# Low parts of gate/up weights on VectorE, later fold products, and attention weights spread over gate/up blocks 9 to 12

## The chip, the cores and the metric

The kernel runs on all 8 cores of one Trainium2 chip, with no traffic between them. Each core has TensorE (PE, matrix products), VectorE (DVE), ScalarE (ACT), GpSimd (POOL) and SyncE (SP, which here only issues DMAs). The metric is the device time of the slowest of the 8 cores, in microseconds (us). Every core runs the same program on other data: cores 0 to 3 share one row of the batch, cores 4 to 7 the other.

## The reference

The input x has 2 rows of 1024 tokens, 256 wide. Three residual layers follow one another, and each normalizes its own input:

```python
x = x + 0.5 * _L0_ffn_ref(_layernorm(x, axis=-1), ...)
x = x + _L0_attn_ref(_layernorm(x, axis=-1), Wq, Wk, Wv, Wo)
x = x + 0.5 * _L0_ffn_ref(_layernorm(x, axis=-1), ...)

# _L0_ffn_ref: a Hadamard transform, a gated product 1024 wide, a transform, a product back
x = fwht(x * SU_ug) / SCALE
x_up = x @ W_up.T * (Wscale_ug[:INTER] * SCALE)
x_gate = x @ W_gate.T * (Wscale_ug[INTER:] * SCALE)
x = jax.nn.silu(x_gate) * x_up
x = fwht(x * SU_dp) / SCALE
x = x @ W_down.T * (Wscale_dp * SCALE)

# _L0_attn_ref: 16 heads of 128, causal, with ALiBi
q = (resid_pre @ Wq.T).reshape(b, s, H, DH)
k = (resid_pre @ Wk.T).reshape(b, s, H, DH)
v = (resid_pre @ Wv.T).reshape(b, s, H, DH)
scores = jnp.einsum('bqhd,bkhd->bhqk', q, k) / math.sqrt(DH)
scores = jnp.clip(scores, -1024.0, 1024.0) + _alibi_mask(H, s, s)[None]
z = jnp.einsum('bhqk,bkhd->bqhd', softmax(scores), v)
out = jnp.einsum('bqhd,ohd->bqo', z, Wo.reshape(d, H, DH))
```

## The kernel before, in words

**Products in two parts.** Every large product runs on numbers that are split into a high part (a copy rounded to the type `fp32r`) and a low part (the number minus its high part). `mm3` (lines 68 to 70) makes of one product three matmuls: high by high, high by low, low by high. So nearly every operand passes through two engines first: ScalarE copies it (high), and VectorE or GpSimd subtracts (low).

**The first layer** runs on all 1024 tokens of the row, in two groups of 512. For each group 8 blocks of 128 of the 1024 inner columns are taken; they are numbered through, gate/up blocks 0 to 7 for the first group and 8 to 15 for the second. A gate/up block n is 12 matmuls (`pe_up_gate`): 6 into a gate bank, 6 into an up bank of PSUM, two banks of each kind in turn. ScalarE then takes the silu of the gate bank (`act_silu`, L566), VectorE multiplies it with the up bank (`dve_hid`, L573), ScalarE copies the high part of the result (L581), VectorE subtracts the low part (L586). The up bank comes free for block n+2 when L573 of block n is done. A down block n is 12 matmuls 256 wide that multiply this result by the folded down weights.

**Weights of the first layer.** The gate/up weights arrive as 8 pieces `raw_ug`. Of each piece ScalarE makes the high part (L1115) and GpSimd the low part (L847, the step `ug_split`); gate/up block n waits for piece n. The down weights are folded with the second Hadamard transform: VectorE does two levels of butterflies over `raw_dn` and `sum_dn` (`dn_sum`, 8 pieces, L1250), a third level (`dn_pair`, 8 pieces, L1256), then TensorE one product for each of four pairs of blocks (`dn_fold`, L1035), VectorE scales its bank (`fold_scale`, L1265), ScalarE copies the high part (`fold_hi`, L1122), VectorE subtracts the low part (`fold_lo`, L1271). The banks of folds 0 and 1 are those in which the down blocks add up, so down block 0 waits for `fold_lo` of both. The banks of folds 2 and 3 are those of the next layernorm transpose, which waits for all four.

**Attention weights.** 32 pieces of 256 KB (q, k, v, o by pair of heads) come through a ring of three buffers `w_raw`. ScalarE makes the high part (L1145), GpSimd the low part (L860), and SyncE issues the load of piece n+3 when the low part of piece n is done. The first three loads are issued at the step `first_weights`, behind a 2 MB store of the folded down weights.

**Order.** `schedule()` (lines 87 to 345) writes one list of steps. Each engine walks through that list and issues its own share of every step, in that order, so that a step's place in the list is its place in the queue of every engine that takes part. An instruction that waits holds up all that is behind it on its engine.

Of the kernel before, what the change touches and what calls it, by code (L numbers as in the profile page):

```python
# [86 lines left out]
def schedule():  # L87
# [54 lines left out]
    add("dn_fold", 1)
    gate_up(5, [("fold_lo", 0)])
    add("fold_scale", 1)
    add("fold_hi", 1)
# [457 lines left out]
def build(nc, x, ug, dn, vecs, ws_dp, wq, wk, wv, wo, c_ident, c_had, c_bias, out):  # L603
    spill = nc.dram_tensor("w_dn_spill", [P, 2 * JC * D], F32).ap()
    whole = ExitStack()
    with whole:
# [179 lines left out]
        def _(sp):  # L786
# [319 lines left out]
        def _(act):  # L1106
# [80 lines left out]
            for kind, *a in SCHEDULE:  # L1187
# [4 lines left out]
                elif kind == "ug_split":  # L1192
# [308 lines left out]
```

## Time and profile before

| | |
|---|---|
| time, median of 3 runs | 331.65 us (318.61, 331.65, 332.29) |
| time of the profiled execution | 317.64 us |
| its span on the slowest core | 315.8 us (cores: 312.9 to 315.8 us) |
| TensorE busy | 294.8 us, 93% of the span |
| VectorE, ScalarE, GpSimd busy | 60%, 45%, 29% |
| granted TensorE clock, mean | 0.972 to 0.978 by core |

The span runs from the first to the last instruction of a core. The clock is a share of TensorE's full 2.4 GHz; 0.50 is its lower level, 1.2 GHz. A busy TensorE at the lower level does half the work. The list of waits tells how long an engine stood still before an instruction, and which engine's work released it.

### The profile page before, as it was taken

The page shows a single profiled execution, that of the slowest core. Times are in us where ns is not written, and L with a number is a line of the kernel's source. Part 1 is how long each engine was busy: PE and PEld are TensorE (multiplying, and loading weights), DVE is VectorE, ACT ScalarE, POOL GpSimd, SP SyncE. Part 2 cuts the span into 40 slices and gives each one's busy share as a digit, 9 for nine tenths or more (in the row PEclk, how much of TensorE's full clock was granted, in tenths as well). Part 3 has the DMA queues.
Part 4 walks back from the last instruction along what each step waited for, and adds up shares of the span by engine and source line. Part 5 has one row for each costly group of instructions (what it writes and reads, how often), then busy time and mean ns, then how long its engine had stood idle before and what let it go on. Part 6 is the DMA issues. An engine that isn't in the chain of part 4 may idle for free.

```text
span 315.8 us, 4853 instructions; the slowest of 8 cores (312.9 to 315.8 us)
## 1 busy us (share of the span) xinstructions
PE 294.8 (93%) x1806; PEld 258.5 (82%) x1806; DVE 190.3 (60%) x449; ACT 143.3 (45%) x291; POOL 91.9 (29%) x95
## 2 busy tenths in 40 slices
PE   8993999999669999997999999999999999998996
PEld 3871789888468978996988989889987899896896
DVE  4899488674122487588755757736765487416343
ACT  3634342334433326647744465624575345313441
POOL 2534001010740031835604761103547034001000
PEclk9997899999967999999999999999999999999999
DMA  6940000920260000212202320000356000000000
GB/s 186 303 144 0 2 2 31 290 63 2 50 147 4 0 17 3 66 66 53 83 3 66 102 70 31 2 0 2 100 191 210 1 3 0 2 0 0 2 0 33
DMA packets 8182, 18.40 MB, mean 58 GB/s; under 512 B 1120, under 2 KB 2016, under 8 KB 7776
## 3 DMA queue, kind: packets, MB, share of 16 engines
q1 hardware_dynamic: 7728, 17.96, 18.6%
q8 instruction: 14, 0.23, 0.3%
q10 hardware_dynamic: 432, 0.14, 0.2%
q14 instruction: 8, 0.07, 0.1%
HBM read 15.48 MB, written 2.36 MB: 56 GB/s over the span
## 4 chain that ended last, share of the span: by engine, by line
PE 79%; DVE 10%; ACT 3%; issue 3%; POOL 2%; DMA 1%; POOLq 0%; DVEq 0%; ACTq 0%
PE bank L68 23%; PE bank L70 22%; PE bank L69 22%; PE bank L925 5%; PE bank L1015 2%; PE bank L528 2%; PE bank L1035 1%; DMA w_raw<-in_wo 1%; POOL w_split L860 1%; DVE raw_dn L1250 1%; DVE ffn_hid L573 1%; DVE p_t L1334 1%; DVE prob L1321 1%; DVE sum_dn L1250 1%; ACT ffn_hid_t L581 1%
## 5 line engine op out<-in xcount | busy, mean ns | idle before, releaser
L866 POOL TENSOR_SCALAR prob<-prob,inv_sum 128x128 f32<-128x128 f32 (+7 forms) x32 | 24.0, 750 | 87.0 <-DVE inv_sum L1416 86.9
L860 POOL TENSOR_TENSOR w_split<-w_raw,w_split 128x512 fp32r<-128x512 f32 x32 | 40.8, 1289 | 22.4 <-ACT w_split L1145 22.4
L68 PE MATMUL bank<-ffn_y_t,w_ug 128*128 128x512 f32 (+1 forms) x100 | 37.8, 378 | 0.1
L69 PE MATMUL bank<-ffn_y_t,w_ug 128*128 128x512 f32 (+1 forms) x100 | 36.0, 360 | 0.0
L70 PE MATMUL bank<-ffn_y_t,w_ug 128*128 128x512 f32 (+1 forms) x100 | 35.9, 359 | 0.0
L68 PE MATMUL bank<-keys,q_abs 128*128 128x512 f32 (+3 forms) x96 | 33.4, 348 | 0.9 <-DVE minus_max L1321 0.9
L573 DVE SCALAR_TENSOR_TENSOR ffn_hid<-bank,vec,ffn_silu 128x512 f32<-128x512 f32 (+1 forms) x24 | 15.8, 659 | 30.5 <-PE bank L70 17.2
L68 PE MATMUL bank<-p_t,value 128*128 128x512 f32 (+1 forms) x96 | 33.4, 348 | 0.5 <-DVE p_t L1334 0.3
L70 PE MATMUL bank<-p_t,value 128*128 128x512 f32 (+1 forms) x96 | 33.3, 347 | 0.0
L69 PE MATMUL bank<-p_t,value 128*128 128x512 f32 (+1 forms) x96 | 33.2, 346 | 0.0
L70 PE MATMUL bank<-keys,q_abs 128*128 128x512 f32 (+3 forms) x96 | 32.9, 342 | 0.0
L69 PE MATMUL bank<-keys,q_abs 128*128 128x512 f32 (+3 forms) x96 | 32.8, 342 | 0.0
L1342 DVE TENSOR_TENSOR mixed<-bank,mixed 128x512 fp32r<-128x512 f32 x16 | 11.0, 690 | 33.3 <-ACT mixed L1184 33.3
L1176 ACT ACTIVATE p_t<-bank 128x512 fp32r<-128x512 f32 (+3 forms) x48 | 21.7, 490 | 19.7 <-PE bank L925 19.6
L1163 ACT ACTIVATE prob<-prob,minus_max 128x128 f32<-128x128 f32 (+7 forms) x32 | 24.7, 773 | 10.3 <-DVE minus_max L1321 10.1
L1334 DVE TENSOR_TENSOR p_t<-bank,p_t 128x512 fp32r<-128x512 f32 (+3 forms) x48 | 25.0, 551 | 3.4 <-ACT p_t L1176 3.4
L1304 DVE TENSOR_SCALAR bank<-bank 128x512 f32<-128x512 f32 (+3 forms) x48 | 25.8, 554 | 1.5 <-PE bank L70 1.3
L1145 ACT ACTIVATE w_split<-w_raw 128x512 fp32r<-128x512 f32 x32 | 19.2, 627 | 14.7 <-DMA w_raw<-in_wk 6.3
L444 POOL TENSOR_TENSOR ln_rstd<-ln_var,minus_half 128x2 f32<-128x2 f32 (+1 forms) x10 | 7.1, 712 | 61.3 <-DVE ln_var L437 61.3
L68 PEld LDWEIGHTS bank<-ffn_y_t,w_ug 128*128 128x128 f32 x100 | 19.7, 197 | 4.2 <-issue 0.8
L581 ACT ACTIVATE ffn_hid_t<-ffn_hid 128x512 fp32r<-128x512 f32 (+1 forms) x20 | 10.9, 546 | 26.8 <-DVE ffn_hid L573 26.8
L925 PE MATMUL bank<-ident,prob 128*128 128x128 f32 x144 | 21.1, 274 | 1.6 <-DVE p_t L1334 1.4
(121 smaller groups left out, 765.9 us busy)
## 6 DMA issues: line engine op xcount, KB each, us to landing
raw_ug<-in_ug SPq DMA_DIRECT2D x8, 256.0 KB, 10.5
w_dn_spill<-q_abs SPq DMA_DIRECT2D x1, 2048.0 KB, 9.6
w_raw<-in_wq SPq DMA_DIRECT2D x8, 256.0 KB, 2.9
w_raw<-in_wk SPq DMA_DIRECT2D x8, 256.0 KB, 2.6
w_raw<-in_wv SPq DMA_DIRECT2D x8, 256.0 KB, 2.7
w_raw<-in_wo SPq DMA_DIRECT2D x8, 256.0 KB, 2.7
q_abs<-w_dn_spill SPq DMA_DIRECT2D x1, 2048.0 KB, 9.0
xs<-in_x SPq DMA_DIRECT2D x4, 256.0 KB, 7.3
```

Source lines behind the costliest of these rows:

```text
L68: nc.tensor.matmul(out, lhs[HI], rhs[HI], start=start, stop=False, **kw)
L69: nc.tensor.matmul(out, lhs[HI], rhs[LO], start=False, stop=False, **kw)
L70: return nc.tensor.matmul(out, lhs[LO], rhs[HI], start=False, stop=stop, **kw)
L573: nc.vector.scalar_tensor_tensor(self.hid[:, n % 2, :], self.up_ps[n % 2][:, 0:self.tokens], self.vec[:, j:j + 1], self.silu[:, n % 2, :], ...
L860: nc.gpsimd.tensor_tensor(split(*a, LO), w_raw[:, n % RAW, :], split(*a, HI).bitcast(F32), ALU.subtract).then_inc(w_lo, 1)
L866: nc.gpsimd.tensor_scalar(row, row, inv_sum[:, u % KT:u % KT + 1], 1.0, ALU.mult, ALU.mult)\
L925: last = nc.tensor.transpose(turn_bank(k)[:, i * P:(i + 1) * P], prob[:, u % PROBS, t * P:(t + 1) * P], ident[:, :])
L1145: nc.scalar.activation(split(kind, pair, HI), w_raw[:, n % RAW, :], ACT.Copy).then_inc(w_hi, 1)
L1163: nc.scalar.activation(row, row, ACT.Exp, scale=-1.0, bias=minus_max[:, g:g + 1], accum_out=row_sum[:, g:g + 1]).then_inc(exp_done, 1)
L1176: nc.scalar.activation(turned_place(u, n, HI), turn_bank(k)[:, 0:cols] .rearrange("p (t q) -> p t q", q=P), ACT.Copy).then_inc(t_hi, 1)
L1304: nc.vector.tensor_scalar(ps, ps, CLIP, -CLIP, ALU.min, ALU.max).then_inc(clip_done, 1)
L1334: nc.vector.tensor_tensor(turned_place(u, n, LO), turn_bank(k)[:, 0:cols] .rearrange("p (t q) -> p t q", q=P), turned_place(u, n, HI).bitc ...
```

## The change

It edits the list of steps and the place of one kind of subtraction.

- The low parts of gate/up pieces 2 to 7 move from GpSimd to VectorE (step `ug_lo`); pieces 0 and 1 stay on GpSimd. The high parts (step `ug_hi`) stay on ScalarE. In blocks 0 to 3 the high part of piece n+4 now stands between the block's silu and its high copy, where it stood behind the block before.
- The eight `dn_sum` pieces are spread: three before block 0 (four before), then one for each of blocks 0 to 4, where two were placed with each of blocks 0 and 1. The `dn_pair` pieces and the fold products follow one to three blocks later: fold 0 behind gate/up block 6 (before: ahead of block 4), fold 1 behind block 7 (before: ahead of block 5), fold 2 behind down block 1, fold 3 behind down block 2.
- Attention weight pieces q0, k0 and q1 are split behind gate/up blocks 9, 10 and 11. Before, all six first pieces stood together behind block 12; now k1, v0 and o0 are left there.

```diff
+WEIGHTS_FIRST = [("q", 0), ("k", 0), ("q", 1), ("k", 1), ("v", 0), ("o", 0)]
@@ schedule()
-    for piece in range(4):
+    add("ug_hi", 2)
+    add("ug_lo", 2)
+    for piece in (0, 1, 2):
         add("dn_sum", piece)
-    for j in (2, 3):
-        add("ug_split", j)
-    for n in (0, 1):
-        gate_up(n, [("dn_sum", 4 + 2 * n)])
-        add("dn_sum", 5 + 2 * n)
-        add("ug_split", 4 + n)
-    for n in (2, 3):
-        gate_up(n, [("dn_pair", n - 2, 0)])
-        add("dn_pair", n - 2, 1)
-        add("ug_split", 4 + n)
+    add("ug_hi", 3)
+    for n in range(5):
+        gate_up(n, [("ug_lo", n + 3), ("ug_hi", n + 4)] if n < 4 else [("ug_lo", n + 3)])
+        add("dn_sum", n + 3)
+    gate_up(5, [("dn_pair", 0, 0), ("dn_pair", 0, 1)])
+    add("dn_pair", 1, 0)
+    add("dn_pair", 1, 1)
+    add("up_gate", 6)
     add("dn_fold", 0)
-    gate_up(4, [("fold_scale", 0)])
+    add("fold_scale", 0)
+    add("hid_split", 6)
     add("fold_hi", 0)
+    add("fold_lo", 0)
+    add("up_gate", 7)
+    add("dn_fold", 1)
+    add("fold_scale", 1)
+    add("hid_split", 7)
+    add("fold_hi", 1)
     add("dn_pair", 2, 0)
...
+    add("fold_lo", 1)
     add("dn_pair", 2, 1)
-    gate_up(6, [("fold_lo", 1)])
+    for n in range(2):
+        add("down", n, None)
     add("ln1_stats", 2)
...
     for n in range(JC, JC + LEAD):
         gate_up(n)
+        if n > JC:
+            add("weight", *WEIGHTS_FIRST[n - JC - 1])
...
-        if n == JC:
-            for w in (("q", 0), ("k", 0), ("q", 1), ("k", 1)):
-                add("weight", *w)
-            for w in (("v", 0), ("o", 0)):
+            for w in WEIGHTS_FIRST[3:]:
                 add("weight", *w)
@@ vector engine
+                elif kind == "ug_lo":
+                    dve.wait_ge(ug_hi, a[0] + 1)
+                    ug_lo_part(nc.vector, a[0]).then_inc(dve_ug_lo, 1)
@@ tensor engine, up_gate
-                        pe.wait_ge(ug_lo, a[0] + 1)
+                        pe.wait_ge(*((ug_lo, a[0] + 1) if a[0] < 2 else (dve_ug_lo, a[0] - 1)))
```

The queue of VectorE from gate/up block 0 to block 2, before. `sum_dn<-raw_dn` 128x4x128 and `raw_dn<-sum_dn` are `dn_sum` pieces, `ffn_hid` is L573 of a block, `ffn_hid_t` its low part:

```order
L1250 TENSOR_TENSOR sum_dn<-raw_dn 128x4x128 x4
L573 SCALAR_TENSOR_TENSOR ffn_hid<-bank,vec,ffn_silu 128x512
L1250 TENSOR_TENSOR raw_dn<-sum_dn 128x2x2x128
L586 TENSOR_TENSOR ffn_hid_t<-ffn_hid,ffn_hid_t 128x512
L1250 TENSOR_TENSOR raw_dn<-sum_dn 128x2x2x128
L573 SCALAR_TENSOR_TENSOR ffn_hid<-bank,vec,ffn_silu 128x512
L1250 TENSOR_TENSOR raw_dn<-sum_dn 128x2x2x128
L586 TENSOR_TENSOR ffn_hid_t<-ffn_hid,ffn_hid_t 128x512
L1250 TENSOR_TENSOR raw_dn<-sum_dn 128x2x2x128
L573 SCALAR_TENSOR_TENSOR ffn_hid<-bank,vec,ffn_silu 128x512
```

The same stretch of the same queue in the changed kernel (`w_ug<-raw_ug` is the low part of a gate/up piece):

```order
L848 TENSOR_TENSOR w_ug<-raw_ug,w_ug 128x512 [waits ug_hi]
L1261 TENSOR_TENSOR sum_dn<-raw_dn 128x4x128 [waits dn_in]
L1261 TENSOR_TENSOR sum_dn<-raw_dn 128x4x128 x2
L579 SCALAR_TENSOR_TENSOR ffn_hid<-bank,vec,ffn_silu 128x512 [waits ffn1_up_done,ffn1_silu_done]
L848 TENSOR_TENSOR w_ug<-raw_ug,w_ug 128x512 [waits ug_hi]
L592 TENSOR_TENSOR ffn_hid_t<-ffn_hid,ffn_hid_t 128x512 [waits ffn1_hi_done]
L1261 TENSOR_TENSOR sum_dn<-raw_dn 128x4x128
L579 SCALAR_TENSOR_TENSOR ffn_hid<-bank,vec,ffn_silu 128x512 [waits ffn1_up_done,ffn1_silu_done]
L848 TENSOR_TENSOR w_ug<-raw_ug,w_ug 128x512 [waits ug_hi]
L592 TENSOR_TENSOR ffn_hid_t<-ffn_hid,ffn_hid_t 128x512 [waits ffn1_hi_done]
L1261 TENSOR_TENSOR raw_dn<-sum_dn 128x2x2x128 [waits dn_summed]
```

Between the L573 of two blocks stand three further operations in both kernels; one of the two `dn_sum` pieces has given its place to a gate/up low part.

The queue of VectorE around fold 1 in the changed kernel, from L573 of block 7 (L579 there) to the second `dn_pair` piece of fold 2. `bank<-bank,ws_rows` is `fold_scale` 1, `q_abs<-bank,vec,q_abs` is `fold_lo` 1:

```order
L579 SCALAR_TENSOR_TENSOR ffn_hid<-bank,vec,ffn_silu 128x512 [waits ffn1_up_done,ffn1_silu_done]
L1276 TENSOR_TENSOR bank<-bank,ws_rows 128x512 [waits fold_ps]
L592 TENSOR_TENSOR q_abs<-ffn_hid,q_abs 128x512 [waits ffn1_hi_done]
L1267 TENSOR_TENSOR sum_dn<-raw_dn 128x256
L1282 SCALAR_TENSOR_TENSOR q_abs<-bank,vec,q_abs 128x256 [waits fold_hi]
L1282 SCALAR_TENSOR_TENSOR q_abs<-bank,vec,q_abs 128x256
L1267 TENSOR_TENSOR sum_dn<-raw_dn 128x256
```

In the kernel before, `fold_lo` 1 stood behind L573 of block 6, with a whole gate/up block of TensorE still ahead of down block 0.

The queue of ScalarE from the silu of gate/up block 11 on, before:

```order
L566 ACTIVATE ffn_silu<-bank,vec 128x512
L581 ACTIVATE ffn_hid_t<-ffn_hid 128x512
L566 ACTIVATE ffn_silu<-bank,vec 128x512
L581 ACTIVATE ffn_hid_t<-ffn_hid 128x512
L474 ACTIVATE keys<-bank 128x512 x2
L1210 ACTIVATE value<-y 128x1024
L1145 ACTIVATE w_split<-w_raw 128x512 x6
L566 ACTIVATE ffn_silu<-bank,vec 128x512
```

And in the changed kernel:

```order
L572 ACTIVATE ffn_silu<-bank,vec 128x512
L587 ACTIVATE ffn_hid_t<-ffn_hid 128x512
L1156 ACTIVATE w_split<-w_raw 128x512
L572 ACTIVATE ffn_silu<-bank,vec 128x512
L587 ACTIVATE ffn_hid_t<-ffn_hid 128x512
L480 ACTIVATE keys<-bank 128x512 x2
L1221 ACTIVATE value<-y 128x1024
L1156 ACTIVATE w_split<-w_raw 128x512 x3
L572 ACTIVATE ffn_silu<-bank,vec 128x512
```

Three of the six high copies ahead of the silu of block 13 (the last row of each) have moved up, one behind each of blocks 9 to 11; their GpSimd halves and the loads that follow them move with them.

## Rows read from the trace of the kernel before

**Rows 1.** The page: span, and the busy share of TensorE.

```profile
span 315.8 us, 4853 instructions; the slowest of 8 cores (312.9 to 315.8 us)
PE 294.8 (93%) x1806; PEld 258.5 (82%) x1806; DVE 190.3 (60%) x449; ACT 143.3 (45%) x291; POOL 91.9 (29%) x95
```

**Rows 2.** Busy time by stretch: PE, PEld, DVE, ACT, POOL, granted PE clock, DMA share, GB/s.

```profile
24.20:29.10 4.90, 0.03 (x2) 0.02 (x1) 4.54 (x6) 1.76 (x4) 2.08 (x2) 0.83 0.00 0
29.10:34.00 4.90, 4.90 (x10) 3.18 (x11) 3.05 (x4) 1.40 (x3) 1.28 (x1) 0.50 0.01 3
37.00:44.00 7.00, 7.00 (x31) 5.63 (x31) 4.66 (x9) 3.45 (x7) 0.00 (x0) 1.00 0.00 1
46.00:49.00 3.00, 3.00 (x27) 3.00 (x27) 2.56 (x8) 0.63 (x1) 0.69 (x1) 1.00 0.00 0
94.60:99.20 4.60, 4.60 (x20) 3.97 (x21) 0.99 (x3) 0.94 (x3) 0.00 (x0) 0.63 0.02 8
```

**Rows 3.** Timeline of TensorE, first layer: start us, us, what, [idle before <-releaser].

```profile
15.56 0.40 PE L68 MATMUL bank<-ffn_y_t,w_ug 128*128 128x512 f32 x1
...
29.08 2.07 PE L1035 MATMUL bank<-sum_dn,raw_had 128*128 128x512 f32 x2 [4.87 <-DVE sum_dn L1256]
...
35.25 1.02 PE L1035 MATMUL bank<-sum_dn,raw_had 128*128 128x512 f32 x2
...
36.34 0.39 PE L69 MATMUL bank<-ffn_y_t,w_ug 128*128 128x512 f32 x1
...
54.84 1.03 PE L465 MATMUL bank<-ident,y 128*128 128x128 f32 x8
...
60.95 0.50 PE L68 MATMUL bank<-ffn_y_t,w_ug 128*128 128x512 f32 x1
```

**Rows 4.** Timeline of VectorE in gate/up blocks 0 to 2.

```profile
19.41 0.69 DVE L586 TENSOR_TENSOR ffn_hid_t<-ffn_hid,ffn_hid_t 128x512 fp32r<-128x512 f32 x1
20.02 1.80 DVE L1250 TENSOR_TENSOR raw_dn<-sum_dn 128x512 f32<-128x512 f32 x1
21.74 0.74 DVE L573 SCALAR_TENSOR_TENSOR ffn_hid<-bank,vec,ffn_silu 128x512 f32<-128x512 f32 x1
22.41 0.68 DVE L1250 TENSOR_TENSOR raw_dn<-sum_dn 128x512 f32<-128x512 f32 x1
```

**Rows 5.** Timeline of GpSimd in the same stretch.

```profile
19.98 1.29 POOL L847 TENSOR_TENSOR w_ug<-raw_ug,w_ug 128x512 fp32r<-128x512 f32 x1 [3.07 <-ACT w_ug L1115]
```

**Rows 6.** Timeline of VectorE, `fold_scale` 1 and `fold_lo` 1.

```profile
41.23 0.69 DVE L1265 TENSOR_TENSOR bank<-bank,ws_rows 128x512 f32<-128x512 f32 x1
...
44.08 0.86 DVE L1271 SCALAR_TENSOR_TENSOR q_abs<-bank,vec,q_abs 128x256 fp32r<-128x256 f32 x2
```

**Rows 7.** Timeline of ScalarE, `fold_hi` 1.

```profile
41.96 0.84 ACT L1122 ACTIVATE q_abs<-bank,vec 128x256 fp32r<-128x256 f32 x2 [1.37 <-DVE bank L1265]
```

**Rows 8.** Timeline of TensorE between gate/up blocks 13 and 14.

```profile
81.30 0.39 PE L70 MATMUL bank<-ffn_y_t,w_ug 128*128 128x512 f32 x1
83.84 0.30 PE L68 MATMUL bank<-keys,w_split 128*128 128x128 f32 x1 [2.15 <-issue]
...
94.56 0.30 PE L68 MATMUL bank<-q_t,w_split 128*128 128x128 f32 x1 [2.81 <-DVE q_t L1291]
...
100.34 0.22 PE L68 MATMUL bank<-q_t,w_split 128*128 128x128 f32 x1
```

**Rows 9.** Timeline of ScalarE in that stretch.

```profile
79.94 1.67 ACT L1145 ACTIVATE w_split<-w_raw 128x512 fp32r<-128x512 f32 x3
...
90.70 0.63 ACT L1145 ACTIVATE w_split<-w_raw 128x512 fp32r<-128x512 f32 x1 [2.35 <-DMA w_raw<-in_wo]
```

**Rows 10.** Timeline of GpSimd in that stretch.

```profile
82.48 3.71 POOL L860 TENSOR_TENSOR w_split<-w_raw,w_split 128x512 fp32r<-128x512 f32 x3
```

**Rows 11.** Timeline of VectorE in that stretch.

```profile
91.94 0.75 DVE L573 SCALAR_TENSOR_TENSOR ffn_hid<-bank,vec,ffn_silu 128x512 f32<-128x512 f32 x1 [11.89 <-ACT ffn_silu L566]
```

**Rows 12.** DMA issues from 49 to 70 us: KB each, median us from issue to landing.

```profile
w_raw<-in_wq SPq DMA_DIRECT2D x2, 256.0 KB, 9.3
```

More of the change, by code:

```diff
@@ L125, in schedule @@
     add("consts")
-    for piece in range(4):
+    add("ug_hi", 2)
+    add("ug_lo", 2)
+    for piece in (0, 1, 2):
         add("dn_sum", piece)
-    for j in (2, 3):
-        add("ug_split", j)
-    for n in (0, 1):
-        gate_up(n, [("dn_sum", 4 + 2 * n)])
-        add("dn_sum", 5 + 2 * n)
-        add("ug_split", 4 + n)
-    for n in (2, 3):
-        gate_up(n, [("dn_pair", n - 2, 0)])
-        add("dn_pair", n - 2, 1)
-        add("ug_split", 4 + n)
+    add("ug_hi", 3)
[6 more added lines that the diff above has]
+    add("up_gate", 6)
     add("dn_fold", 0)
-    gate_up(4, [("fold_scale", 0)])
+    add("fold_scale", 0)
+    add("hid_split", 6)
     add("fold_hi", 0)
+    add("fold_lo", 0)
[4 more added lines that the diff above has]
+    add("fold_hi", 1)
     add("dn_pair", 2, 0)
[L142 to L145, printed above, removed]
+    add("fold_lo", 1)
     add("dn_pair", 2, 1)
-    gate_up(6, [("fold_lo", 1)])
+    for n in range(2):
+        add("down", n, None)
     add("ln1_stats", 2)
-    gate_up(7, [("dn_pair", 3, 0)])
-    add("dn_pair", 3, 1)
     add("dn_fold", 2)
@@ L153, in schedule @@
     add("fold_hi", 2)
+    add("dn_pair", 3, 0)
+    add("dn_pair", 3, 1)
     add("ln1_stats", 3)
     add("fold_lo", 2)
-    for n in range(3):
-        add("down", n, None)
+    add("down", 2, None)
     add("dn_fold", 3)
+    add("ln1_apply", 2)
     add("fold_scale", 3)
     add("fold_hi", 3)
-    for part in (2, 3):
-        add("ln1_apply", part)
+    add("ln1_apply", 3)
     add("fold_lo", 3)
@@ L672, in build @@
         ug_hi, ug_lo, had_set = sem("ug_hi"), sem("ug_lo"), sem("had_set")
+        dve_ug_lo = sem("dve_ug_lo")
         dn_summed, ws_in = sem("dn_summed"), sem("ws_in")
@@ L817, in _ @@
                     sp.wait_ge(fold_lo, len(FOLDS))
-                    sp.wait_ge(ug_lo, JC)
+                    sp.wait_ge(ug_lo, 2)
+                    sp.wait_ge(dve_ug_lo, JC - 2)
                     for n in range(RAW):
@@ L837, in _, with ug_lo_part @@
             sp.wait_ge(spilled, 16)
+        def ug_lo_part(engine, j):
+            return engine.tensor_tensor(ug_place(j, LO), raw_ug[:, j, :], ug_place(j, HI).bitcast(F32), ALU.subtract)
         @block.gpsimd
@@ L846, in _ @@
                     pool.wait_ge(ug_hi, n + 1)
-                    nc.gpsimd.tensor_tensor(ug_place(n, LO), raw_ug[:, n, :], ug_place(n, HI).bitcast(F32),
-                                            ALU.subtract).then_inc(ug_lo, 1)
+                    ug_lo_part(nc.gpsimd, n).then_inc(ug_lo, 1)
                 elif kind in ("ln1_stats", "ln2_stats", "ln3_stats"):
@@ L1129, in weight @@
                     act.wait_ge(fold_lo, len(FOLDS))
-                    act.wait_ge(ug_lo, JC)
+                    act.wait_ge(ug_lo, 2)
+                    act.wait_ge(dve_ug_lo, JC - 2)
                 slot = weight_slot(kind, pair)
@@ L1191, in _ @@
                         nc.scalar.activation(had[:, n, :], raw_had[:, :], ACT.Copy, scale=scale).then_inc(had_set, 1)
-                elif kind == "ug_split":
+                elif kind in ("ug_split", "ug_hi"):
                     ug_split(*a)
```

## The prediction

> **What bounds the kernel now.** The page comes first: TensorE is busy 93% of the span [rows 1], so only what keeps TensorE still, or at its lower clock, is worth anything. TensorE's waits and timeline then show three waits over 2 us: 4.87 us ahead of fold 0 [rows 3], 2.15 us ahead of the q products and 2.81 us ahead of the next ones [rows 8]. Busy time by stretch gives the clock: after the first wait 0.50 for 4.9 us, after the last one 0.63 over 4.6 us [rows 2]. The change touches just these two places; the rest of the span is dense work that it doesn't touch.
>
> Place A, gate/up blocks 0 to 4. In the wait, VectorE is busy 4.54 of 4.90 us [rows 2]: TensorE waits for VectorE's butterflies. The timeline says why VectorE is late. The same `dn_sum` operation takes 0.68 us alone and 1.80 us when it starts beside a GpSimd low part of 1.29 us [rows 4, 5], and one per block does. A block costs VectorE 0.67 (L573, start to next start) + 0.61 (L586) + 0.68 + 1.80 = 3.76 us. TensorE needs 2.80: in 7.00 us it starts 30 matmuls 512 wide (31 rows less one running already), 0.233 us each, 12 to a block [rows 2].
>
> Place B, between gate/up blocks 13 and 14. L573 of block 13 waits 11.89 us for its silu [rows 11]. That silu stands in ScalarE's queue behind six weight copies; three start at 79.94 us, but the last only at 90.70, after a wait for its load [rows 9]. The ring of three buffers lets each later load go out only when GpSimd has finished an earlier piece, and GpSimd's three first ones take 3.71 us from 82.48 on [rows 10].
>
> **The change, part by part: place A.** I follow TensorE from the start of gate/up block 1 (15.56) to that of block 8 (60.95), 45.39 us now [rows 3]. A fold product costs 0.86 us (35.25 to 36.34 holds it and one matmul, 1.09 - 0.233) [rows 3]; a down block 1.44 us (27 rows in 3.00 us, less two already running, is 0.12 us each, times 12) [rows 2].
>
> VectorE's new block: L573 0.67, L586 0.61, one gate/up low part and one `dn_sum`. The trace has no such low part on VectorE; the bounds are 0.61 us, the subtraction L586 with the same shape and types, and 1.80, the slowest of this size [rows 4]. I take 0.61, because GpSimd is idle in this stretch after the change. Sum 0.67 + 0.61 + 0.61 + 0.68 = 2.57 us, under TensorE's 2.80, so TensorE sets the pace: blocks 1 to 7 take 19.6 us and fold 0 0.86, to 36.02. The six added waits of VectorE for a high part cost nothing: the copy is issued behind the silu of the same block, about 0.6 us, while L573 waits for the up products. SP's waits on the new counter are met 20 us early.
>
> Fold 1 is then issued at 36.02 and there is nothing to put behind it: down block 0 needs `fold_lo` 1. That chain is 1.02 us product [rows 3], 0.73 from `fold_scale` to `fold_hi` [rows 6, 7], 0.84 `fold_hi` [rows 7], 0.86 `fold_lo` [rows 6] and some 0.1 of signals, so down 0 starts at 39.6. TensorE is free from 36.9: **a new wait of 2.7 us**. From there six downs (8.64), folds 2 and 3 (1.72), and the piece from the layernorm transpose to block 8, 6.11 us (54.84 to 60.95) [rows 3]. `fold_lo` 3, which that transpose waits for, comes at about the same moment; I add 0.2. Block 8 starts at 39.6 + 8.64 + 1.72 + 6.11 + 0.2 = 56.3. Gain 4.7 us at full clock.
>
> Now the clock. The first wait was followed by a low stretch: 29.08 to 35.25 is 6.17 us for a fold and 12 matmuls, 3.66 at full clock, so 2.5 us lost in 4.9 us of low clock, 0.5 per us [rows 2, 3]. The wait of 2.81 us gave (1 - 0.63) x 2 x 4.6 = 3.4 us of low clock [rows 2, 8]. The new wait is nearest to that one: 3.4 x 0.5 = 1.7 us lost; bounds 0 and 2.5. **Place A gains 4.7 - 1.7 = 3.0 us.**
>
> **Place B.** From the last matmul of block 13 (81.30 + 0.23 = 81.5) to the product behind block 14 (100.34) are 18.8 us [rows 8]. In it lie 36 matmuls 128 wide, one down and one gate/up block; at 0.12 us even for the narrow ones 4.32 + 1.44 + 2.80 = 8.6 us. So 10.2 us are waits and low clock. After the change q0, k0 and q1 are split and the next three loads issued one to three blocks earlier, at 2.80 us a block. ScalarE has three copies left, which took 1.67 us together [rows 9], and reaches the silu of block 13 at about 81.6, when its bank is ready. The q products find both their weights.
>
> What is late next: GpSimd still does three weight pieces from 82.5 to 86.2 [rows 10], and L586 of block 13 falls into them; the q low parts stand behind it and the following products wait for those. By the 1.80 us of rows 4 it can be held for what is left of one GpSimd operation, 0 to 1.24 us, of which a down block hides the first 0.8; I take 0.4 us. The three moved pieces meet VectorE in blocks 9 to 11, where it has only L573 and L586: 1.28 + 1.24 = 2.5 us, under 2.80, so nothing. **Place B gains 9.8 us.**
>
> The row shows a `dn_sum` of 0.68 us stretched to 1.80 beside 1.29 us of GpSimd [rows 4, 5]. The Trainium skill has the rule behind it (SBUF — State Buffer, "Who interferes with whom"): a VectorE instruction with two SBUF inputs and a GpSimd one that reads SBUF exclude each other for a whole instruction, whoever starts first. By that rule the trace agrees at place A (1.80 is near 1.29 + 0.6); it speaks against the other half of the change, three GpSimd pieces put beside L586, and by it the sum would be higher by at most 3 x 1.24 us, were nothing there hidden.
>
> The moved loads: the first three take 9.3 us to land behind the 2 MB store [rows 12]. They go out at `fold_lo` 3, about 51, and ScalarE wants the first behind block 9, near 65: 4 to 5 us to spare.
>
> **Sum.** 3.0 + 9.8 = 12.8 us. The profiled execution took 317.64 us; 317.64 - 12.8 = **304.8 us**. That execution lies 14.0 us below the median shown, 331.65, and 1 us below the lowest of the three, 318.61. The sum is for an execution like the profiled one.
>
> **The rivals.**
> 1. No low clock after the new wait: 303.1 us. For it: the 2.15 us wait was followed by products at full clock. Against: that clock fell after the next short pause, and the other two long waits both led to a low stretch.
> 2. More is left over: a low stretch of 4.9 us or a second one, L586 of block 13 held by GpSimd for more than one operation (the rule above works here, up to 2.4 us), a fold chain with longer signals. 306 to 308 us.
> 3. The change doesn't do what it says at A: `dn_sum` is slow of itself and not from GpSimd. A block then costs VectorE 0.67 + 0.61 + 0.61 + 1.80 = 3.69 us, five blocks lose 0.9 each, 4.5 us: 309.3; with the new low parts as slow too, 10 us: 315. Against it: 0.68 and 1.80 are one operation with one shape [rows 4].
> 4. Slower: the clock. Fold 1 right ahead of down 0 leaves a wait that was not there, and if TensorE then stays at 1.2 GHz through the downs and gate/up blocks 8 to 13 (37 us of work at full clock), each us costs at least 6.17 / 3.66 - 1 = 0.69 more: 26 us lost, 304.8 - 1.7 + 26 = 329 us. It decides against the change from 21 us of such work on. Against it: both low stretches of rows 2 ended within 5 us of dense work.
>
> **How the numbers follow.** The forecast has 0.52, rival 1 0.15, rival 2 0.23, rival 3 0.07 (a third of it at 315), rival 4 0.03. A difference under 2% (6.4 us) counts as no change. Faster by over 2%, under 311.2: 0.52 + 0.15 + 0.23 + two thirds of 0.07, less a little for what I don't see in rival 2, 0.92. Within 2% 0.06, slower 0.02. For an execution like the profiled one the range is 302 to 308. The three runs shown spread by 13.7 us for one kernel, with two of them near the top; a figure taken from such runs can lie that much higher, so the range goes up to 304.8 + 13.7 = 318.5, and down to 301.5 for the cores' own spread.
>
> **What would show it.** Block 4 of gate/up starts near 24 us with no wait; no VectorE operation of 512 columns is near 1.8 us between 14 and 40 us; TensorE stands still for 2.7 us behind fold 1 with L1282 (the `fold_lo` of the changed kernel) as releaser, and the clock is low for some 3.4 us within the next 8. Gate/up block 8 starts at 58. L573 of block 13 waits under 1 us for its silu, and from the end of block 13 to the product behind block 14 it is 9 us. I am wrong if VectorE's blocks take over 2.80 us, if ScalarE waits for a load between blocks 9 and 13, or if the low clock lasts beyond 6 us.

## The result and the profile after

The changed kernel takes 0.9606 of the time of the kernel before, 95% interval 0.9564 to 0.9647. On the execution of before that I reckoned with, 317.64 us, that is 305.1 us; I had said 304.8. The plain median of four executions is 319.96 us (319.85, 320.06, 321.01, 305.86), 1.5 us above the top of my range. In the first three of them two cores of one die ran at a mean granted clock of 0.90 and took some 318 us while the other six took 302 to 304 us, and the ratio leaves such executions out, for both kernels.

The profile is of the first of the four, in which cores 6 and 7 were those two, so I read core 1, 304.1 us. The page for that core (the words "slowest of 8 cores" stand on every page):

```profile
span 304.1 us, 4854 instructions; the slowest of 8 cores (302.1 to 318.0 us)
PE 290.5 (96%) x1806; PEld 256.5 (84%) x1806; DVE 188.8 (62%) x455; ACT 142.7 (47%) x291; POOL 83.7 (28%) x89
```

TensorE's busy share is 96% instead of 93% [rows 1], in a span 11.7 us shorter. The list of TensorE's waits (engine, line, what it waited for: us in total, times, longest) has one line in the place of 4.87, 2.15 and 2.81 us [rows 3, 8]:

```profile
PE bank L68 <- DVE q_abs L1282: 2.6, 1, 2.6
```

It is the only single wait over 2 us, for `fold_lo`. Place A on the timeline of TensorE, answering to rows 3 (start, us, what, count, [idle before]):

```profile
16.03 0.40 PE L68 MATMUL bank<-ffn_y_t,w_ug 128*128 128x512 f32 x1
...
32.83 1.02 PE L1045 MATMUL bank<-sum_dn,raw_had 128*128 128x512 f32 x2
...
36.46 1.02 PE L1045 MATMUL bank<-sum_dn,raw_had 128*128 128x512 f32 x2
40.05 0.46 PE L68 MATMUL bank<-q_abs,ffn_hid_t 128*128 128x256 f32 x1 [2.57 <-DVE q_abs L1282]
...
58.40 0.50 PE L68 MATMUL bank<-ffn_y_t,w_ug 128*128 128x512 f32 x1
```

Fold 0 starts 16.80 us after gate/up block 1, six blocks of 2.80 with no wait. Then come the wait of 2.57 us and, in busy time by stretch (the columns of rows 2), a low clock:

```profile
37.30:40.10 2.80, 0.23 (x2) 0.05 (x1) 2.76 (x7) 1.47 (x3) 0.00 (x0) 1.00 0.00 0
40.10:42.00 1.90, 1.90 (x9) 1.90 (x10) 1.31 (x6) 0.00 (x0) 0.44 (x1) 0.53 0.00 0
42.00:44.00 2.00, 2.00 (x13) 2.00 (x12) 0.00 (x0) 0.00 (x0) 0.25 (x1) 0.59 0.00 0
44.00:46.00 2.00, 2.00 (x14) 1.52 (x14) 0.41 (x1) 0.00 (x0) 0.00 (x0) 1.00 0.00 0
```

VectorE is busy 2.76 of these 2.80 us, in which TensorE stands still: it works through block 7 and fold 1. In gate/up block 1 no operation of VectorE is stretched as in rows 4; each takes 0.68 to 0.75 us, and L579 comes every 2.80 us:

```profile
19.10 0.75 DVE L579 SCALAR_TENSOR_TENSOR ffn_hid<-bank,vec,ffn_silu 128x512 f32<-128x512 f32 x1
19.77 0.68 DVE L848 TENSOR_TENSOR w_ug<-raw_ug,w_ug 128x512 fp32r<-128x512 f32 x1
20.55 0.69 DVE L592 TENSOR_TENSOR ffn_hid_t<-ffn_hid,ffn_hid_t 128x512 fp32r<-128x512 f32 x1
21.16 0.69 DVE L1261 TENSOR_TENSOR raw_dn<-sum_dn 128x512 f32<-128x512 f32 x1
21.90 0.75 DVE L579 SCALAR_TENSOR_TENSOR ffn_hid<-bank,vec,ffn_silu 128x512 f32<-128x512 f32 x1
```

Place B, again TensorE, answering to rows 8:

```profile
78.71 0.39 PE L70 MATMUL bank<-ffn_y_t,w_ug 128*128 128x512 f32 x1
78.94 0.22 PE L68 MATMUL bank<-keys,w_split 128*128 128x128 f32 x1
...
87.21 0.22 PE L68 MATMUL bank<-q_t,w_split 128*128 128x128 f32 x1
```

The q products follow block 13 with no wait. From the end of block 13 (78.94) to the product behind block 14 (87.21) it is 8.27 us, where it was 18.8, and the clock is 1.00. ScalarE, VectorE and GpSimd in that stretch, answering to rows 9, 10 and 11:

```profile
77.35 1.67 ACT L1156 ACTIVATE w_split<-w_raw 128x512 fp32r<-128x512 f32 x3
78.91 0.69 ACT L572 ACTIVATE ffn_silu<-bank,vec 128x512 f32<-128x512 f32 x1
```

```profile
79.63 0.75 DVE L579 SCALAR_TENSOR_TENSOR ffn_hid<-bank,vec,ffn_silu 128x512 f32<-128x512 f32 x1 [2.17 <-ACT ffn_silu L572]
81.08 0.69 DVE L592 TENSOR_TENSOR ffn_hid_t<-ffn_hid,ffn_hid_t 128x512 fp32r<-128x512 f32 x1 [0.70 <-ACT ffn_hid_t L587]
```

```profile
79.90 4.26 POOL L870 TENSOR_TENSOR w_split<-w_raw,w_split 128x512 fp32r<-128x512 f32 x3
```

The silu stands behind three copies instead of six. L592 falls among GpSimd's three pieces and takes its 0.69 us; it is GpSimd that gets longer, 4.26 us instead of 3.71.

### The profile page after: what moved, and what is told of

It is laid out like the page before. It is cut to its first block, busy times and chain, and to the rows that moved or that the text cites. A ratio compares the mean times of both kernels' runs of the same rounds, so it can differ in the third digit from the quotient of the medians.

```text
span 318.0 us, 4854 instructions; the slowest of 8 cores (302.1 to 318.0 us)
## 1 busy us (share of the span) xinstructions
PE 306.0 (96%) x1806; PEld 272.5 (86%) x1806; DVE 189.3 (60%) x455; ACT 143.6 (45%) x291; POOL 83.6 (26%) x89
## 4 chain that ended last, share of the span: by engine, by line
PE 92%; DVE 5%; issue 1%; ACT 1%; POOL 0%; POOLq 0%; DVEq 0%; ACTq 0%
PE bank L68 27%; PE bank L70 26%; PE bank L69 26%; PE bank L935 6%; PE bank L1025 2%; PE bank L534 2%; PE bank L1045 1%; PE bank L471 1%; DVE p_t L1345 1%; DVE prob L1332 1%; PE bank L1039 1%; DVE ln_stats L436 0%; DVE y L458 0%; POOL ln_rstd L450 0%; DVE own_x L1366 0%
## 5 line engine op out<-in xcount | busy, mean ns | idle before, releaser
L68 PE MATMUL bank<-ffn_y_t,w_ug 128*128 128x512 f32 (+1 forms) x100 | 37.8, 378 | 0.1
L70 PE MATMUL bank<-ffn_y_t,w_ug 128*128 128x512 f32 (+1 forms) x100 | 37.1, 371 | 0.0
L69 PE MATMUL bank<-ffn_y_t,w_ug 128*128 128x512 f32 (+1 forms) x100 | 37.0, 370 | 0.0
L68 PE MATMUL bank<-keys,q_abs 128*128 128x512 f32 (+3 forms) x96 | 34.8, 363 | 0.9 <-DVE minus_max L1332 0.9
L68 PE MATMUL bank<-p_t,value 128*128 128x512 f32 (+1 forms) x96 | 34.1, 356 | 0.4 <-DVE p_t L1345 0.3
L70 PE MATMUL bank<-keys,q_abs 128*128 128x512 f32 (+3 forms) x96 | 34.2, 357 | 0.0
L69 PE MATMUL bank<-keys,q_abs 128*128 128x512 f32 (+3 forms) x96 | 34.2, 357 | 0.0
L70 PE MATMUL bank<-p_t,value 128*128 128x512 f32 (+1 forms) x96 | 34.0, 355 | 0.0
L69 PE MATMUL bank<-p_t,value 128*128 128x512 f32 (+1 forms) x96 | 34.0, 354 | 0.0
L579 DVE SCALAR_TENSOR_TENSOR ffn_hid<-bank,vec,ffn_silu 128x512 f32<-128x512 f32 (+1 forms) x24 | 15.9, 662 | 20.0 <-PE bank L70 19.4
L935 PE MATMUL bank<-ident,prob 128*128 128x128 f32 x144 | 22.1, 284 | 1.5 <-DVE p_t L1345 1.3
L68 PEld LDWEIGHTS bank<-ffn_y_t,w_ug 128*128 128x128 f32 x100 | 20.5, 205 | 3.2 <-DVE ffn_y_t L548 0.5
L68 PE MATMUL bank<-q_abs,ffn_hid_t 128*128 128x256 f32 x64 | 20.6, 322 | 2.6 <-DVE q_abs L1282 2.6
```

Source lines behind the costliest of these rows:

```text
L68: nc.tensor.matmul(out, lhs[HI], rhs[HI], start=start, stop=False, **kw)
L69: nc.tensor.matmul(out, lhs[HI], rhs[LO], start=False, stop=False, **kw)
L70: return nc.tensor.matmul(out, lhs[LO], rhs[HI], start=False, stop=stop, **kw)
L579: nc.vector.scalar_tensor_tensor(self.hid[:, n % 2, :], self.up_ps[n % 2][:, 0:self.tokens], self.vec[:, j:j + 1], self.silu[:, n % 2, :], ...
L935: last = nc.tensor.transpose(turn_bank(k)[:, i * P:(i + 1) * P], prob[:, u % PROBS, t * P:(t + 1) * P], ident[:, :])
```

## The experiments

My theory of the result: the two places are independent; A gains because VectorE's block fell under TensorE's, and gives some of it back in the wait behind fold 1 and the low clock after it; B gains because ScalarE reaches the silu in time. The rivals: at A it is the new order that gains and not the engine that does the subtraction (or the reverse), and the late folds cost nothing or more than they seem. Nine kernels ran in twelve runs (the suffix `_2` marks a second run), in three groups, each group beside the kernel before on one chip. Its medians there were 318.91, 319.63 and 318.66 us. A ratio is always to that kernel.

### One place at a time

`a_only` leaves the attention weights where they were; `b_only` is the kernel before with the weights alone moved.

```diff
 # a_only
-        if n > JC:
-            add("weight", *WEIGHTS_FIRST[n - JC - 1])
...
-            for w in WEIGHTS_FIRST[3:]:
+            for w in WEIGHTS_FIRST:
```

> Only the part for gate/up blocks 0 to 7 and the folds; the six attention weight pieces stand together behind block 12 as before. Theory (the two places add up): place A is worth 45.39 - 42.37 = 3.0 us by the two traces, place B nothing, so 3.0 us under before, ratio near 0.990; the wait for the silu of block 13 stays near 12 us. Rival (the waits of place B fall otherwise once the work ahead is moved, so that the low clock behind them is longer or shorter): off that by up to 1.7 us, one more or one less low stretch.

> Only the attention weights: q0, k0, q1 behind gate/up blocks 9 to 11; the rest as before. Theory: place B is worth 18.8 - 8.3 = 10.5 us and is independent of place A, ratio near 0.967; TensorE keeps the 4.9 us wait ahead of fold 0 and the low clock behind it. Rival (the gain of B leans on A, since the moved copies need free time on ScalarE): under 8 us, ratio over 0.975.

Measured: `a_only` 0.9906 (0.9872 to 0.9939), 315.55 us; `b_only` 0.9672 (0.9642 to 0.9702), 308.42 us. The losses from 1, 0.0094 and 0.0328, sum to 0.042; the whole change has 0.039. **The places add up** within the intervals, and B is worth some three times A. In `b_only` the stretch of place B runs at full clock and place A is as before (busy time by stretch, core 0):

```profile
30.00:34.00 4.00, 3.13 (x5) 1.83 (x6) 3.64 (x5) 1.15 (x2) 1.80 (x2) 0.50 0.02 4
80.00:92.00 12.00, 12.00 (x83) 10.94 (x83) 5.03 (x10) 6.24 (x12) 6.62 (x4) 1.00 0.24 66
```

### Place A: the order or the engine

`new_order_pool` has the order of the change but all low parts on GpSimd. `old_order_dve` has the old order with low parts 2 to 7 on VectorE, each where `ug_split` stood.

```diff
 # new_order_pool
-                if kind == "ug_split":
+                if kind in ("ug_split", "ug_lo"):
...
-                elif kind == "ug_lo":
-                    dve.wait_ge(ug_hi, a[0] + 1)
-                    ug_lo_part(nc.vector, a[0]).then_inc(dve_ug_lo, 1)
```

> The changed kernel with all low parts of the gate/up pieces on GpSimd, in the changed order of steps. It tells the place of the subtraction from the order. Theory 1 (whoever starts first holds the other; the order now puts the GpSimd operation beside L573, which reads PSUM and isn't held): VectorE has 0.6 us less per block, hardly any operation near 1.8 us, and the time is that of the changed kernel within 1 us. Theory 2 (GpSimd beside VectorE always costs one 1.8 us operation per block): a block costs VectorE 0.67 + 0.61 + 1.80 = 3.1 us against 2.8 of TensorE, five blocks lose 0.3 each, 1.5 us more than the changed kernel.

> The kernel before with one edit: the low parts of pieces 2 to 7 run on VectorE, at the places of the old order. Weights as before. Theory (the meeting with GpSimd made VectorE late): a block costs VectorE 0.67 + 0.61 + 2 x 0.68 + 0.61 = 3.25 us in blocks 0 and 1 and 2.6 in blocks 2 and 3, the pair for fold 0 is ready near 26 instead of 29 us, the wait ahead of fold 0 shrinks from 4.9 to about 2 us, and since no later fold is waited for, the gain is 3 us at constant clock losses and up to 5.5 with the low stretch gone: as much as the whole of place A in the change, or more. Rival (the new places of the folds are what pays): under 1.5 us.

Measured: `new_order_pool` 0.9633 (0.9606 to 0.9661), in the third group as `new_order_pool_2` 0.9626 (0.9594 to 0.9659), beside the unchanged change there as `after_again` at 0.9596 (0.9569 to 0.9622).

> The changed kernel, unedited, on the same chip and in the same rounds as the three kernels that follow, so that differences under 1% can be read. Every theory: ratio to before near 0.961.

> The changed order with all low parts on GpSimd, beside the changed kernel. Theory (in the new order only the first three dn_sum pieces meet GpSimd, 4.1 us for three instead of 1.9, and VectorE makes that up before fold 0 because its blocks have one operation less): same time as the changed kernel within 0.3%. Rival (the 2.2 us stay on the path): 0.6% over it.

So **with the new order, putting the subtraction on VectorE is worth some 0.3%, not told apart from nothing**: the intervals overlap both times. GpSimd and VectorE still hold each other up where they meet. VectorE and GpSimd of `new_order_pool`, core 3:

```profile
15.53 4.09 DVE L1258 TENSOR_TENSOR sum_dn<-raw_dn 128x512 f32<-128x512 f32 x3
...
22.20 0.74 DVE L579 SCALAR_TENSOR_TENSOR ffn_hid<-bank,vec,ffn_silu 128x512 f32<-128x512 f32 x1
23.64 0.69 DVE L592 TENSOR_TENSOR ffn_hid_t<-ffn_hid,ffn_hid_t 128x512 fp32r<-128x512 f32 x1 [0.70 <-ACT ffn_hid_t L587]
...
24.85 0.74 DVE L579 SCALAR_TENSOR_TENSOR ffn_hid<-bank,vec,ffn_silu 128x512 f32<-128x512 f32 x1
```

```profile
15.68 5.09 POOL L846 TENSOR_TENSOR w_ug<-raw_ug,w_ug 128x512 fp32r<-128x512 f32 x3 [1.80 <-ACT w_ug L1123]
22.12 1.31 POOL L846 TENSOR_TENSOR w_ug<-raw_ug,w_ug 128x512 fp32r<-128x512 f32 x1 [1.35 <-ACT w_ug L1123]
```

Three `dn_sum` take 4.09 us beside GpSimd's pieces, against 1.89 us in the changed kernel. But from 22 us on each piece starts together with L579, which takes 0.74 us with it as without it, and is over (23.43) before L592 starts (23.64), which had to wait for ScalarE anyway. Two things of the new order make this so. The high copy that releases GpSimd (L1123) now stands ahead of the block's own high copy, so GpSimd starts with L579 and not with a `dn_sum` [rows 4, 5]; and one `dn_sum` fewer in a block leaves the gap behind L579. VectorE's block is 2.65 us. The Trainium skill (SBUF — State Buffer, "Who interferes with whom") says that a VectorE instruction with at most one SBUF input, outside the 2-port modes, does not contend with GpSimd. L579 has one of its inputs in PSUM, and the trace agrees: 0.74 us.

The runs do not separate a third thing from these two: fold 0 comes 16.80 us after gate/up block 1 instead of 13.52 [rows 3], which gives VectorE more time whether it is held up or not.

`old_order_dve` came to 0.9848 (0.9819 to 0.9877), 313.89 us: a gain of 4.8 us, inside what I expected and **more than the 3.0 us of place A of the change** by the medians (the interval of `a_only`, 0.9872 to 0.9939, just touches this one). TensorE's waits and VectorE's timeline there (core 6):

```profile
PE bank L1037 <- ACT ffn_silu L566: 1.9, 1, 1.9
```

```profile
22.41 0.68 DVE L1253 TENSOR_TENSOR raw_dn<-sum_dn 128x512 f32<-128x512 f32 x1
23.01 0.69 DVE L1376 TENSOR_TENSOR w_ug<-raw_ug,w_ug 128x512 fp32r<-128x512 f32 x1
```

No operation of the block is stretched, VectorE's block with two `dn_sum` is 3.25 us (20.36 to 23.61, L573 to L573), and the wait ahead of fold 0 shrinks from 4.87 to 1.9 us. So either cure alone keeps `dn_sum` at 0.68 us in these blocks. The old order keeps the folds early, and has no wait behind fold 1. With place B added:

> The old order of the gate/up and fold steps with the low parts on VectorE, which alone measured 0.985, together with the attention weights spread as in the change, which alone measured 0.967. Theory (places add up): 0.985 + 0.967 - 1 = 0.952, that is 2.7 us under the changed kernel, so the late folds of the change give away more than they bring. Rival (the two overlap): 0.960, no better than the change.

Measured: 0.9556 (0.9523 to 0.9589), 305.57 us, between the two theories and not told apart from the 0.9606 or the 0.9596 of the change, which were measured on other chips. On this group's chip the clock was 0.81 for a while early in the kernel (last section), so which theory holds stays open.

### What the late fold 1 costs

`fold1_early` moves fold 1 ahead of gate/up block 7, right behind fold 0, with its scale, high and low part; nothing else changes. `warm_wait` keeps the late fold and puts 18 matmuls of no use into the wait (the step `keep_warm`, which the kernel has elsewhere too), so that only the clock should differ.

```diff
 # fold1_early
     add("up_gate", 6)
     add("dn_fold", 0)
+    add("dn_fold", 1)
     add("fold_scale", 0)
     add("hid_split", 6)
     add("fold_hi", 0)
+    add("fold_scale", 1)
     add("fold_lo", 0)
+    add("fold_hi", 1)
+    add("fold_lo", 1)
     add("up_gate", 7)
-    add("dn_fold", 1)
-    add("fold_scale", 1)
     add("hid_split", 7)
-    add("fold_hi", 1)
     add("dn_pair", 2, 0)
-    add("fold_lo", 1)
 # warm_wait
     add("dn_pair", 2, 1)
+    add("keep_warm", 6, 18)
     for n in range(2):
         add("down", n, None)
```

> The changed kernel with fold 1 straight behind fold 0, ahead of gate/up block 7, and its scale, high and low part ahead of the silu and L573 of block 7. Theory (what place A still loses is the 2.6 us wait at down block 0 and the low clock behind it, 1.7 us): the dn_pair pieces that fold 1 needs are done at 33.1 us, fold 1 can start at 34, fold_lo 1 is ready within 0.3 us of the end of block 7; 3.9 us under the changed kernel, ratio to the kernel before near 0.949. Rival (the chain only moves: VectorE's queue makes L573 of block 7 late and TensorE waits for it at the next gate/up or down block): at most 1.5 us under the changed kernel.

> The changed kernel with 18 matmuls 256 wide (0.12 us each, 2.2 us together) that compute nothing which is used, put between fold 1 and down block 0, so into the wait of 2.6 us. It measures the price of the clock by itself: the wait for fold_lo 1 stays, only TensorE isn't still. Theory (the low stretch behind the wait costs 1.7 us): the clock stays at 1.00 through 40 to 44 us and the time is 1.7 us under the changed kernel, ratio to before near 0.955. Rival (the low stretch has nothing to do with that wait): same time as the changed kernel, 0.961, low clock still there.

Measured: 0.9533 (0.9498 to 0.9568) and 0.9593 (0.9554 to 0.9632). On that group's chip the clock was 0.81 early in the kernel, and the change itself had not run there. So both ran again on another chip beside it:

> The kernel fold1_early once more, beside the changed kernel. In the first run TensorE's wait at down block 0 fell from 2.6 to 0.2 us. Theory: wait and low stretch together, 4.1 us, 1.3% under the changed kernel, and under warm_wait by the 2.6 us of the wait. Rival: half of that, since other low stretches come in its place.

> The kernel warm_wait once more, beside the changed kernel itself. In the first run its clock stayed at 1.00 where the changed kernel has 0.53, but die 0 of that chip had a low stretch of its own at 16 to 34 us, so the times can't be set side by side. Theory (that low stretch costs 1.7 us): 0.5% under the changed kernel. Rival (another pause takes its low stretch instead, or the matmuls put in delay down block 0): within 0.2% of it.

Measured: `fold1_early_2` 0.9476 (0.9451 to 0.9501), 301.73 us; `warm_wait_2` 0.9552 (0.9526 to 0.9578), 304.52 us; the change beside them 0.9596, 305.81 us. **The late fold 1 costs 4.1 us.** By `warm_wait_2` 1.3 of them are the clock's, but its interval overlaps with that of the change beside it (0.9569 to 0.9622). The cores of `after_again` give the price more closely, since two of the eight kept the full clock behind the same wait. Down block 0 and gate/up block 8 on core 0, with the low stretch, and on core 4, without it:

```profile
39.39 0.39 PE L68 MATMUL bank<-q_abs,ffn_hid_t 128*128 128x256 f32 x1 [2.58 <-DVE q_abs L1282]
...
57.73 0.50 PE L68 MATMUL bank<-ffn_y_t,w_ug 128*128 128x512 f32 x1
```

```profile
39.78 0.39 PE L68 MATMUL bank<-q_abs,ffn_hid_t 128*128 128x256 f32 x1 [2.58 <-DVE q_abs L1282]
...
56.63 0.51 PE L68 MATMUL bank<-ffn_y_t,w_ug 128*128 128x512 f32 x1
```

That is 18.34 us against 16.85: the low stretch costs 1.5 us. (The other five cores with it need 18.33 to 18.35, the other one without it 16.82.) TensorE in `fold1_early_2`, core 0:

```profile
32.84 1.88 PE L1045 MATMUL bank<-sum_dn,raw_had 128*128 128x512 f32 x4
...
37.70 0.39 PE L68 MATMUL bank<-q_abs,ffn_hid_t 128*128 128x256 f32 x1 [0.18 <-DVE q_abs L1282]
```

The wait is 0.18 us, and `fold_lo` of both folds is done in one go, for the most part under gate/up block 7. In `warm_wait_2` (core 4) the down block starts as late as in the change, 3.59 us after fold 1, but the clock stays up:

```profile
36.08 1.02 PE L1046 MATMUL bank<-sum_dn,raw_had 128*128 128x512 f32 x2
36.53 2.69 PE L1032 MATMUL bank<-signed,had 128*128 128x256 f32 x18
39.67 0.39 PE L68 MATMUL bank<-q_abs,ffn_hid_t 128*128 128x256 f32 x1 [0.45 <-DVE q_abs L1283]
```

```profile
40.00:42.00 2.00, 2.00 (x19) 2.00 (x18) 1.03 (x5) 0.00 (x0) 0.69 (x1) 1.00 0.00 0
```

The row has nineteen matmuls in 2 us, where that of the change at 40.10 us has nine in 1.9; both count those already running. `fold1_early_2` is the fastest kernel of this study, 16.9 us under the kernel before and 4.1 under the change.

### Place B: moving v0 and o0 only

`vo_late` is the kernel before with the copies of v0 and o0 moved from ahead of the silu of block 13 to behind gate/up block 14. q0, k0, q1 and k1 stay together.

```diff
-            for w in (("v", 0), ("o", 0)):
-                add("weight", *w)
...
         if n == JC + 2:
             a_items(0, 1, 0)
+            for w in (("v", 0), ("o", 0)):
+                add("weight", *w)
```

> The kernel before with one edit at place B: the pieces v0 and o0 are split two blocks later, behind the product that follows block 14; q0, k0, q1, k1 stay together behind block 12. It tells ScalarE's wait for loads from the mere number of copies. Theory (the silu of block 13 stands behind the last load): only k1 still has to be waited for, it lands at 86.2 us, so the silu starts at 86.9 instead of 91.2 and 4.3 us are gained, ratio near 0.986. Rival (the four pieces of GpSimd and the q products bound this stage): under 1.5 us, over 0.995.

Measured: 0.9867 (0.9830 to 0.9904), 314.99 us, 4.6 us under before. ScalarE of core 3:

```profile
88.69 0.63 ACT L1145 ACTIVATE w_split<-w_raw 128x512 fp32r<-128x512 f32 x1 [4.70 <-DMA w_raw<-in_wk]
89.23 0.67 ACT L566 ACTIVATE ffn_silu<-bank,vec 128x512 f32<-128x512 f32 x1
```

With two copies fewer ahead of it the silu still stands behind the fourth, which waits 4.70 us for a load that could go out only when GpSimd had finished a buffer. But TensorE does not wait for it any more. Its waits there, GpSimd in the same stretch, and the clock in busy time by stretch:

```profile
86.21 0.30 PE L68 MATMUL bank<-keys,w_split 128*128 128x128 f32 x1 [2.15 <-issue]
...
88.68 0.44 PE L68 MATMUL bank<-keys,w_split 128*128 128x128 f32 x1 [0.94 <-issue]
```

```profile
84.86 3.72 POOL L860 TENSOR_TENSOR w_split<-w_raw,w_split 128x512 fp32r<-128x512 f32 x3
```

```profile
86.00:100.00 14.00, 12.85 (x73) 12.25 (x74) 3.71 (x7) 4.13 (x9) 3.86 (x4) 0.76 0.26 75
```

The wait of 2.81 us is gone; those of 2.15 and 0.94 us behind "issue" stay. They end as GpSimd ends its first and its third piece (3.72 us for three, so near 86.1 and 88.6 us), which are the low parts of q0 and q1, and the q products wait for these in the code. From the end of block 13 (83.91) to the product behind block 14 (98.65) it is 14.7 us: 4.1 under before, 6.5 over the change. The 6.5 are these two waits, 3.1 us, and most of the rest the low clock, which is 0.50 from 88.7 to 95.0 us. So by this trace **somewhat under half of B's gain is had by taking copies away from ahead of the silu, and the larger part by having the low parts of q0 and q1 ready before block 13 ends**, which the change does by splitting the first three pieces under blocks 9 to 11. It also sends the later loads earlier; no run does that alone, and in `vo_late` TensorE waits for none of them.

## Why the prediction held, and where it missed

**Place A: 3.0 us predicted, 3.0 measured** (block 1 to block 8, 45.39 before, 42.37 now).

- VectorE's block under TensorE's: held. The new low part, bounded by 0.61 and 1.80 us, takes 0.68 us and 0.6 us from start to start, as L586 did.
- Fold 1 20.46 us after block 1: 20.43. Down block 0 24.04 us after it: 24.02. The wait 2.7 us: 2.57, with L1282 as releaser.
- A low stretch of 3.4 us: the rows above give ((1 - 0.53) x 1.9 + (1 - 0.59) x 2.0) x 2 = 3.4 us. Its price of 1.7 us was too high: it is 1.5 by the cores of `after_again` (1.3 by `warm_wait_2`). I had taken a matmul at the lower level to need twice the time; on core 1 one 256 wide takes 0.214 us there against 0.12, so it does 0.56 of its work there and not half, and 0.44 us are lost in each us of low clock.
- The 3.0 us came out exactly by luck: from down block 0 to block 8 I had reckoned 16.67 us at full clock, and it is 16.85. The two misses, 0.2 us each, cancel.
- The cause I gave, "VectorE takes the low parts, so GpSimd no longer holds it", was one of two sufficient ones: by the runs the new order alone does it. The sum came out the same, since both leave VectorE's block under 2.80 us. The profile before could not tell the one reason from the other, and I did not name the other as a rival.

**Place B: 9.8 us predicted, 10.5 measured** (18.8 before, 8.27 now). Two terms were too large. The hold of 0.4 us on L586 of block 13 did not come: L592 takes its 0.69 us, and GpSimd's three pieces take 0.55 us longer (4.26 - 3.71), at a place where TensorE waits for nothing. I had named whoever starts second as the one held, and then let only VectorE lose. The other 0.3 us: narrow matmuls take 0.11 us (24 in 2.63 us), not 0.12. Loads and copies went as said: no copy waited for a load, the three moved pieces lie one behind each of blocks 9 to 11, at 1.30 us of GpSimd each. My sign "L573 of block 13 waits under 1 us for its silu" missed as worded: it idles 2.17 us with the silu as releaser. But VectorE was merely early. The silu starts at 78.91, right behind the copies, and nothing on TensorE waits for it. What I had not worked out is which wait each part of B removes: by `vo_late` the larger part of the 10.5 us are the waits for the low parts of q0 and q1 and the low clock behind them.

**The sum: 12.8 predicted; 3.0 + 10.5 = 13.5 at the two places; 11.7 between the spans of core 2 before and core 1 now.** The step that failed is the sentence that the rest of the span is dense work that the change doesn't touch. It has two short pauses in the attention part, 0.94 and 0.65 us, the same before and after, and on core 1 of the changed kernel they are followed by a low stretch which core 2 of before did not have. TensorE's timeline and busy time by stretch of core 1 now:

```profile
133.93 0.30 PE L68 MATMUL bank<-keys,q_abs 128*128 128x128 f32 x1 [0.94 <-DVE minus_max L1332]
...
135.44 1.19 PE L935 MATMUL bank<-ident,prob 128*128 128x128 f32 x6 [0.65 <-DVE p_t L1345]
```

```profile
130.00:142.00 12.00, 10.41 (x64) 9.41 (x63) 8.53 (x25) 8.27 (x19) 8.35 (x8) 0.86 0.29 85
```

The same stretch of core 0 now, and that of core 2 before with the same two pauses in it (its third figure from the end is the clock):

```profile
130.00:142.00 12.00, 10.41 (x77) 9.41 (x76) 9.56 (x25) 8.73 (x20) 8.47 (x8) 1.00 0.26 88
```

```profile
142.00:156.00 14.00, 12.41 (x88) 11.13 (x87) 11.22 (x30) 10.67 (x22) 8.49 (x8) 1.00 0.27 77
```

By clock 0.14 x 12 x 2 = 3.4 us at the lower level again. From the end of the first of the two pauses to the end of the span core 1 now needs 170.2 us and core 2 before 168.7, so this stretch costs 1.4 us. Another 0.5 us lies ahead of both places: block 1 starts at 16.03 us on core 1 and at 15.56 on core 2 before, which is within what cores of one execution differ by (fold 0 starts between 31.67 and 32.83 us on cores 0 to 5 now). 13.5 - 0.5 - 1.4 = 11.6, against 11.7 by the spans. Core 0, without the stretch, is 302.1 us, 13.7 under core 2 of before. Misses of opposite sign, 0.7 us at place B against 1.9 outside both places, left a total within 1.1 us of what I said; that part of the agreement is luck.

**The rivals.** Rival 1, no low clock: refuted on most cores, true on some (below). Rival 2, more left over: no second stretch at A and no longer hold at B, but a low stretch elsewhere. Rival 3, `dn_sum` slow of itself: refuted by 0.68 or 0.69 us for each of those in blocks 0 to 4. Rival 4, the clock stuck low for the downs: refuted, the stretch ended within 4 us.

## What to carry to other kernels

When an operation takes longer in some places than in others, look for what the engine beside it starts at that moment; there are then two cures, another engine or another order, and an experiment that applies each alone shows which of them the time needs. Place a product that heads a serial chain over other engines one whole block of independent matmuls ahead of its first user: here that alone was worth 4.1 us, more than the 3.0 us that place A of the change had brought. Ask of each wait in a stretch by itself what ends it: at place B two of TensorE's three waits had another cause than the late silu. Count small waits in parts of the kernel that a change doesn't touch as a possible low stretch each, since with eight cores the slowest one sets the time.

## What was not expected of the hardware

**A pause doesn't decide the clock by its length alone.** The wait of about 2.6 us behind fold 1 was followed by a low stretch on most cores and on some by none. In `after_again`, core 0 and core 4, same kernel, same wait (2.58 us on core 4):

```profile
38.00:48.00 10.00, 8.58 (x46) 7.34 (x47) 5.74 (x20) 1.27 (x4) 1.16 (x2) 0.83 0.00 0
```

```profile
38.00:48.00 10.00, 8.19 (x56) 7.02 (x57) 7.25 (x23) 1.66 (x4) 1.38 (x2) 1.00 0.00 0
```

Six of its eight cores had it, cores 0 to 5 of the changed kernel's first profile, and six of eight in `a_only`; with the wait filled by matmuls (`warm_wait_2`) none of eight had it. The two short pauses (0.94 and 0.65 us) were followed by one on three of eight cores before, on four of six and five of eight in the change, on two of eight in `fold1_early_2`. In that last kernel, six cores had a mean granted clock of 1.000. Why one core and not another is not settled by these runs.

**A third value of the clock.** Cores 6 and 7 of the changed kernel's first profile, and all eight cores in the profiles of the second group, showed 0.81 in dense work, between the two levels, with no pause ahead of it. In `fold1_early` it lasted from some 17 to 33 us on cores 0 to 3 and to some 25 us on cores 4 to 7; on cores 6 and 7 of the changed kernel it lasted to some 178 us, and then the clock was 1.00 with TensorE as busy as before. Core 6 of the changed kernel:

```profile
20.00:38.00 18.00, 18.00 (x69) 14.51 (x68) 14.93 (x25) 9.22 (x16) 0.00 (x0) 0.81 0.00 1
```

TensorE is busy 18.00 of 18.00 us there, and a matmul 512 wide takes 0.26 us instead of 0.233. The Trainium skill (TensorE: Matmul & The Clock Gate, "Seeing it yourself", the warning on the peak-current limiter) has such a value, 13/16, for a whole die once three of its cores run dense matmuls, for as long as the load lasts. The value agrees. The condition agrees at most in part: in the second group whole dies had it, but it ended with the load going on; in the changed kernel's first profile, with all eight cores in the same dense work, six stayed at full clock in this stretch, two cores of the same die among them; and in the executions of the change that took 305 to 306 us every core has a mean clock of 0.987 or more.
